# Rounding streamed weights on ScalarE at the head of a unit instead of on VectorE in its middle

**Profile.** The page is one execution under the profiler, slowest core; times in us unless marked ns, Lnnn a source line. Parts: engine busy times, 40 slices in busy tenths (PEclk is TensorE's granted clock), DMA queues, the critical chain, the costliest instruction groups (busy, mean ns, idle before and its releaser), DMA issues.

```text
span 1267.6 us, 29100 instructions
## 1 busy us (share of the span) xinstructions
PE 1212.7 (96%) x7072; PEld 1036.1 (82%) x7072; DVE 948.0 (75%) x2295; ACT 854.0 (67%) x2170; POOL 544.2 (43%) x570
## 2 busy tenths in 40 slices
PE   6998999999999999999999999999999999999997
PEld 3565788888888888888888888888888888888886
DVE  2335787788877887788877887788877887777775
ACT  2232777677766777677766777677766777677775
POOL 6761444444444444444444444444444444433331
PEclk9998999999999999999999999999999999999999
DMA  6672222222222222222222222222222222222220
GB/s 176 233 255 104 88 70 69 79 87 77 70 70 87 85 71 69 79 87 77 70 70 87 82 71 72 79 87 77 70 70 87 79 68 72 75 66 83 63 68 27
DMA packets 37607, 109.50 MB, mean 86 GB/s; under 512 B 7512, under 2 KB 7640, under 8 KB 36570
## 3 DMA queue, kind: packets, MB, share of 16 engines
q1 hardware_dynamic: 25288, 68.44, 16.1%
q0 software_dynamic: 11152, 36.72, 9.9%
q10 hardware_dynamic: 1154, 4.19, 0.9%
HBM read 103.03 MB, written 6.29 MB: 86 GB/s over the span
## 4 chain that ended last, share of the span: by engine, by line
PE 84%; DVE 7%; issue 4%; DVEq 2%; DMA 1%; ACT 1%; POOL 0%; SPq 0%; ACTq 0%; POOLq 0%
PE ps_q L794 14%; PE ps_o L696 11%; PE ps_o L694 10%; PE ps_o L695 10%; PE ps_ring L858 8%; PE ps_s L694 6%; PE ps_s L696 6%; PE ps_s L695 6%; DVE pt_lo L1028 3%; DVE w_hi L97 2%; PE ps_l L726 2%; PE ps_ring L820 2%; PE ps_q L828 2%; DVEq L97 1%; PE ps_kv L794 1%
## 5 line engine op out<-in xcount | busy, mean ns | idle before, releaser
L622 ACT ACTIVATE prob<-prob,low 128x640 f32<-128x640 f32 x256 | 210.8, 824 | 127.8 <-DVE low L1112 127.8
L473 POOL TENSOR_TENSOR v_lo<-v_raw,v_hi 128x512 fp32r<-128x512 f32 x64 | 83.4, 1303 | 428.2 <-DVE v_hi L1085 428.2
L1028 DVE TENSOR_TENSOR pt_lo<-ps_ring,pt_hi 128x512 fp32r<-128x512 f32 x320 | 212.1, 685 | 64.5 <-ACT pt_hi L582 64.5
L1112 DVE CUSTOM_DVE_ANT_0 prob<-ps_s,mask,q_gain 128x640 f32<-128x640 f32 x256 | 216.2, 882 | 36.2 <-PE ps_s L696 34.2
L582 ACT ACTIVATE pt_hi<-ps_ring 128x512 fp32r<-128x512 f32 x320 | 182.9, 593 | 65.6 <-PE ps_ring L858 62.0
L858 PE MATMUL ps_ring<-ident,prob 128*128 128x128 f32 x1280 | 185.0, 275 | 30.8 <-DVE pt_lo L1028 28.4
L858 PEld LDWEIGHTS ps_ring<-ident,prob 128*128 128x128 f32 x1280 | 149.9, 140 | 69.2 <-DVE pt_lo L1028 38.2
L627 ACT ACTIVATE prob<-prob,inv 128x640 f32<-128x640 f32 x256 | 196.9, 817 | 0.0
L794 PE MATMUL ps_q<-w_hi,x_s 128*128 (+1 forms) x512 | 171.2, 395 | 0.0
L694 PE MATMUL ps_s<-kt_hi,qt_hi 128*128 (+1 forms) x512 | 159.6, 312 | 1.5 <-DVE low L1112 1.5
L696 PE MATMUL ps_s<-kt_hi,qt_lo 128*128 (+1 forms) x512 | 159.1, 311 | 0.0
(11 more groups left out here) (141 smaller groups left out, 2618.7 us busy)
## 6 DMA issues: line engine op xcount, KB each, us to landing
x_s<-xt_split SPq DMA_DIRECT2D x64, 512.0 KB, 3.2
w_raw<-w_qkvo_dram SPq DMA_DIRECT2D x55, 320.0 KB, 2.8
w<-w_t_dram SPq DMA_DIRECT2D x8, 1024.0 KB, 6.4
xt_split<-x3t ACTq DMA_DIRECT2D x8, 512.0 KB, 3.7
w_raw<-w_qkvo_dram POOLq DMA_DIRECT2D x9, 320.0 KB, 4.5
xbt<-x_t_dram SPq DMA_DIRECT2D x8, 256.0 KB, 2.8
xb<-x_dram SPq DMA_DIRECT2D x8, 256.0 KB, 3.8
out_dram<-y SPq DMA_DIRECT2D x8, 256.0 KB, 2.1
```

Of the source, the lines that this page charges most:

```text
L473: nc.gpsimd.tensor_tensor(vl, v_raw[:, :], vh.bitcast(F32), ALU.subtract).then_inc(v_split, 1)
L622: nc.scalar.activation(prob[:, h, :], prob[:, h, :], ACT.Exp, bias=low[:, h:h + 1], scale=-1.0, accum_out=total[:, h:h + 1]).then_inc(exp_ ...
L1028: return nc.vector.tensor_tensor(dst, src, high.bitcast(F32), ALU.subtract)
L1112: nc.vector.tensor_tensor_reduce(out=prob[:, h, :], in0=ps_s[:, score_slot(h):score_slot(h) + KEYS], in1=mask[:, :], scale=q_gain[:, h:h + ...
```

**Old kernel.**

| what | value |
|---|---|
| time, median of three (lowest to highest) | 1270.43 us (1269.92 to 1272.0) |
| span of the profiled execution | 1267.6 us |
| PE busy | 1212.7 us, 96% |
| DVE busy | 948.0 us, 75% |
| ACT busy | 854.0 us, 67% |
| POOL busy | 544.2 us, 43% |
| DVE `w_hi<-w_raw`, 128x640, x55 | 65.0 us, 1181 ns each |
| POOL `w_lo<-w_raw,w_hi`, 128x640, median | 1550 ns each |
| chain that ended last | PE 84%, DVE 7%, issue 4%, DVEq 2% |
| granted TensorE clock, 200 to 1100 us and 1125 to 1250 us | 1.00 and 1.00 |

**Computes.**

```python
x = x + lora_layer_0(x); x = x + lora_layer_1(x); x = x + lora_layer_2(x)   # 8 sequences, 128 x 512
# attention layer, 32 query heads, 8 key heads, head size 128, 512 cached keys + 128 new ones
q = rope(rmsnorm(x @ Wq.T)); k = rope(rmsnorm(x @ Wk.T)); v = x @ Wv.T
k_all = concat(k_cache[block_table], k); v_all = concat(v_cache[block_table], v)
scores = where(valid, q @ k_all.T * SCALE, -1e30)
o = softmax(scores) @ v_all
x = x + o @ Wo.T
```

**Modification.** The rounding of the chunk moves from VectorE (ahead of its first `chunk_low`) to ScalarE (after `out_high`, ahead of the first exponential). On GpSimd the low part moves from the end of the step to its head, ahead of the values' low part. The loops of ScalarE and VectorE are split at other units to match.

```diff
@@ GpSimd, step
                         vh = v_hi[:, 0:CCH, :].rearrange("p c d -> p (c d)")
+                        if weights:
+                            pool.wait_ge(w_rounded, n + AHEAD + 1)
+                            weight_low(n + AHEAD, w_raw[:, 0, :]).then_inc(w_split, 1)
                         pool.wait_ge(v_hi_out, n + 1)
...
                             norm_factors(n + 1)
-                        if weights:
-                            pool.wait_ge(w_rounded, n + AHEAD + 1)
-                            weight_low(n + AHEAD, w_raw[:, 0, :]).then_inc(w_split, 1)
@@ ScalarE
+                    def weights_high(n):
+                        act.wait_ge(w_raw_in, 16 * (n + 1))
+                        weight_high(copy, n + AHEAD, w_raw[:, 0, :]).then_inc(w_rounded, 1)
+
-                    def step(n, keys, last, first=False):
+                    def step(n, weights, keys, last, first=False):
...
                             out_high(n - 1)
+                        if weights:
+                            weights_high(n)
                         exps(n, 0)
...
+                    step(0, True, True, False, first=True)
+                    with act.Fori(1, UNITS - AHEAD) as n:
+                        step(n, True, True, False)
+                    with act.Fori(UNITS - AHEAD, UNITS - 2) as n:
+                        step(n, False, True, False)
@@ VectorE, step
                             add_out(n - 1)
-                        if weights:
-                            weights_high(n)
                         chunk_low(n, 0, 1)
...
+                    step(0, False, first=True)
+                    with dve.Fori(1, UNITS - 1) as n:
+                        step(n, False)
+                    step(UNITS - 1, True)
```

More of the change, by code:

```diff
@@ L675, in _ @@
                     store(B - 1)
[L676 to L680, removed]
+                    step(0, True, True, False, first=True)
[3 more added lines that the diff above has]
+                        step(n, False, True, False)
+                    step(UNITS - 2, False, False, False)
+                    step(UNITS - 1, False, False, True)
                     out_high(UNITS - 1)
@@ L1085, in values_high @@
                         nc.vector.tensor_copy(v_hi[:, 0:CCH, :].rearrange("p c d -> p (c d)"), v_raw[:, :]).then_inc(v_hi_out, 1)
-                    def weights_high(n):
-                        dve.wait_ge(w_raw_in, 16 * (n + 1))
-                        weight_high(nc.vector.tensor_copy, n + AHEAD, w_raw[:, 0, :]).then_inc(w_rounded, 1)
                     def cached_low(u):
@@ L1127, in chunk_low, with step @@
                         rest(pt_lo[:, c, :], ps_ring[:, bank, :], pt_hi[:, c, :]).then_inc(pt_lo_out, 1)
-                    def step(n, weights, last, first=False):
+                    def step(n, last, first=False):
                         if not first:
```

**Predicted.** TensorE was taken to set the pace of the unit loop, with one wait a unit. Giving back 0.56 us in each of 55 units, 31 us, takes 1270.4 to 1239.5 us, predicted between 1235 and 1249 us.

**After the run.** Faster: a run takes 2.3% less time than it did.

| | before | after |
|---|---|---|
| time, median (lowest to highest), us | 1270.18 (1267.66 to 1272.0) | 1241.57 (1237.01 to 1244.68) |
| ratio, 95% interval | | 0.9765 (0.9738 to 0.9792) |
| span of the profiled execution, us | 1267.6 | 1235.3 |
| one unit that streams weights, us | 17.85 | 17.27 |

The kernel became 28.6 us faster, 2.3%; the forecast was 1239.5 us. The unit's length is the mean distance between VectorE's writes of `ot_lo` from unit to unit, over the 53 distances after the first, in the trace.

A forecast was written before the change was run, and what follows sets the result against it.

The forecast's parts named there:

- the wait for the first `pt_lo`: TensorE's one wait in each unit, 0.46 us idle, because VectorE's rounding of 640 weight columns stands right before that write.
- on the path in 55 units: Unit loop: VectorE's rounding of the weights lies on the path in 55 of the 64 units.
- The size: Units with weights take 17.83 us, those without 17.27 us: 0.56 us a unit, 55 x 0.56 = 31 us given back.
- ScalarE's hole of 1.69 us: Head of a unit, after copying ot_hi: the rounding fits, taking 0.83 us and ending about 0.8 us before low comes.
- GpSimd's low part: In GpSimd's 6.50 us idle before v_lo at 608.33: takes 1.55 us, from about 605.9 to 607.4, not moving v_lo.
- The danger that was named: Late chunk or GpSimd's subtraction slowing VectorE's two score passes, 0.9 us or more a unit: 1289 us; slower 0.03.
- the earlier load: The next chunk's load can start earlier in the unit, well before ScalarE asks for it; no separate size given.
- The step that failed: VectorE, before the first pt_lo: the weight rounding is 1.19 us long, and the change takes it out of VectorE's order.

**Why the prediction was right, and what it had wrong.**

**The main cause.** In the kernel before, VectorE's rounding of a 128x640 chunk of weights took 1.18 us in 54 of the 55 units that stream weights, and 0.70 us of it was a hold-up by GpSimd, which was adding the rotated queries at that moment (from 613.93 to 615.22 us in the unit read, with the rounding starting at 614.39). In each of the 54 the rounding ended 0.36 us after that sum; in the first unit, where it was over before the sum began, it took 0.48 us. That made VectorE late with the first low part of the probabilities, for which TensorE waited 0.46 us a unit. With one semaphore wait added on GpSimd alone, so that its sum starts after the rounding, the rounding took 0.48 us, a unit went from 17.85 to 17.31 us, and the kernel took 1244.7 us against 1273.6 us for the kernel before beside it. The change itself, at 17.27 us a unit and 1241.6 us (1270.2 us before), ends the same collision by taking the rounding to ScalarE.

By the Trainium skill, "SBUF — State Buffer", section "Who interferes with whom", a VectorE copy or cast in a 2-port mode needs a port pair that it shares with GpSimd; whichever engine issues first has the pair for its whole instruction, and the other is blocked until then. This case agrees as far as the sum goes: with the sum under way the rounding took 1.18 us and ended a fixed 0.36 us after it, without it 0.48 us. Since 0.36 us is 0.12 us less than the rounding takes by itself, not quite all of it was held back. That the pair is what they met on is the page's account; the traces show the hold-up and not the port.

**What TensorE waits for, and where.** The prediction named the wait for the first `pt_lo` as the only one in a unit and the rounding as what made it late. Right: the wait fell from 28.4 us in 56 places to 2.7 us in 2. It put this on the path in 55 units. It was 54: in the first of them the rounding took 0.48 us already.

**The size.** It was read from the last units of the same kernel, which stream nothing: 17.27 us against 17.83, times 55, makes 31 us. The unit loop gave 30.9 us (1119.27 to 1088.34 us between the first and the last of VectorE's writes of `ot_lo`, one a unit). The medians differ by 28.6 us, 2.3 us less.

Where traces scatter is the part before the first `ot_lo`, which took 139.9 to 147.5 us in the six traces of this study. The first load of weights, which stands in the chain there, took 5.8 to 9.4 us. And from the first query projection to the first `ot_lo` it was 33.3 us in the kernel before, 35.8 us in the changed one and 35.7 to 36.0 us in the four others. TensorE's granted clock differs there. The twelve matmuls of the key and value projection in that stretch, before and after:

```profile
133.32 1.38 PE ps_kv L794 x12
```

```profile
130.82 2.56 PE ps_kv L802 x12
```

The granted clock was 1.00 (2.4 GHz) from 133 to 135 us before, and 0.50 (1.2 GHz) from 130.8 to 133.4 us after; in the six microseconds from 124 us on, ahead of that fall, TensorE was busy for 3.89 us. Whole executions of one kernel differ by more still: with the added wait, three took 1244.67 to 1244.89 us at a mean granted clock of 0.993, and one 1238.05 us at 0.997. That such differences make the missing 2.3 us of the medians is likely, not shown.

**The holes.** ScalarE's hole of 1.69 us took the rounding, as forecast, in 0.74 us; the estimate was 0.83. GpSimd's low part took 1.57 us as forecast, but began 1.82 us after ScalarE's copy of `ot_hi` had started, some 0.3 us later than put; 0.5 us are left between its end and `v_lo`, where the forecast left 0.9. It ended just as VectorE began its own rounding of the values, which stayed at 0.43 us. The danger that was named, that GpSimd's subtraction slows VectorE's score passes beside it, did not come: they took 0.88 us before and after.

**GpSimd's move.** The forecast let the earlier load help. With ScalarE's part alone the kernel took 1241.45 us, at 17.27 us a unit, the same as with the whole change, so GpSimd's new place is worth nothing that these times can show.

**The step that failed.** The prediction took the 1.19 us as the length of the rounding, as work that the change takes out of VectorE's order. It is 0.48 us of work and 0.70 us of waiting inside the instruction, which the profile books as busy. The total came out right, because it was read from units without any rounding and not from that duration. But the reason was wrong in what it implies: the rounding need not leave VectorE. Put on VectorE into the hole ahead of the sum into `y`, it took 0.48 us and the kernel 1245.8 us; and moved to ScalarE at the same middle of the unit it gave only 17.4 us (1256.2 us), where the rounding on VectorE, with either edit, and at the head of the unit on ScalarE gave 28 to 32 us, since ScalarE's first `pt_hi` then came 0.25 us later.

**What to carry to other kernels.**

Before moving an instruction, compare its duration with that of its like elsewhere on the same engine: VectorE's rounding of 512 columns took 0.43 us, of 640 columns 1.18 us, and that odd ratio was the finding. The same instruction took 0.48 us in the first unit of the very same trace. Then look at what GpSimd does in the same microsecond; a wait that keeps the two apart may give the whole gain. And where a kernel has iterations without the work in question, their length prices its removal better than the instruction's own duration.

**What the runs showed of the hardware.**

A hold-up between VectorE and GpSimd does not show as idle time: the held instruction simply reads longer, 1.18 us instead of 0.48, on every one of 54 occurrences, and its end follows the other's at a fixed distance, 0.36 us.

It depends on what GpSimd runs, and on which starts first. The addition of two 128x512 tiles, started 0.46 us ahead, held the rounding up. The issue of an indirect gather (0.97 us), started 0.09 us ahead in 52 units, did not, nor was it longer itself. In the two units where the rounding started ahead of the gather, the gather took 1.17 and 1.07 us; two units are too few to say more.

Nor does every VectorE instruction suffer. Beside the very sum that had held the rounding up, two `pt_lo` took 1.29 us with the added wait and 1.27 us in the kernel before, where the sum was over. Beside GpSimd's subtraction for `w_lo`, `pt_lo` kept its 0.69 us in the kernel before, and the score pass its 0.88 us in the one after.
